# Gated slot attention and an FP4 feed-forward layer on one core: masked copies of levels 3 to 6 issued behind the second weighing of the mixes on GpSimd, and waits dropped that another wait covers

## Chip, cores, metric

One core of one Trainium2 chip runs the whole kernel in one launch. The metric is the device time in microseconds; three runs of the kernel before gave 2529.08, 2529.15 and 2532.68, median 2529.15. Where the text speaks of the profiled execution, that is one further execution, recorded by the hardware profiler.

## What is computed

The input is 8 sequences of 256 tokens with 256 channels. A layer norm goes ahead of each of two blocks with a residual. The first block is gated slot attention with 16 heads of width 128 and 128 slots; the second is a feed-forward layer whose weights are unpacked from 4-bit codes. The attention, per head, is a recurrence over the tokens:

```python
q = short_conv(h @ Wq, cq)
k = short_conv(h @ Wk, ck)
v = short_conv(h @ Wv, cv)
w = short_conv(h @ Ww, cv)
...
def step(carry, xs):
    gt = jnp.exp(g_t)
    bw = b_t[:, :, None] * w_t
    Sk = Sk * gt[:, :, None, :] + k_t[..., :, None] * bw[:, :, None, :]
    Sv = Sv * gt[..., None] + bw[..., None] * v_t[:, :, None, :]
    s = jnp.einsum('bhd,bhdm->bhm', q_t, Sk) * SCALE
    a = jax.nn.softmax(s, axis=-1)
    o_t = jnp.einsum('bhm,bhmd->bhd', a, Sv)
```

Here w is normalised per head, g is a log-sigmoid, b a sigmoid; the result is normalised, gated and projected with Wo.

## The kernel before

A tile is one head with 512 tokens (two sequences); 16 heads by 4 groups make 64 tiles. The recurrence is not run token by token: within 128 tokens the products of the decays are built by doubling, in levels k = 0 to 6 of runs of 2, 4, ... 128 tokens, and a level 7 joins the two halves of a sequence. Each level gives one masked product for the scores and one for the output.

The work is a pipeline of steps, written out by hand for each engine in one function step(engine, a, b, c, d). A step works at once on four tiles: a is the newest (projections, convolution, the first three decay levels), b the one before (levels 3 to 6, the scores), c (softmax weights, the mixes, that is the output's masked products) and d (normalising, gate, projection with Wo, residual). Four steps are unrolled ahead of the loop, the loop over the heads 1 to 15 holds four unrolled steps, and three steps end it. There is no scheduler: the order on each engine is the order of the lines, and engines wait for each other through semaphores with at_least (line 50), which waits until a counter has reached a number. Inside the loop that number depends on the loop's variable, so it stands in a register; different factors of the tile's number need different registers, and working them out is an instruction of the engine's sequencer.

The names that matter, with lines:
- GpSimd: grow(i, k) builds level k+1 of the decays, as two scans (L483, L486), from halves, which ScalarE's keep_half(i, k) (L751) wrote. cut(i, low, high) (L494) multiplies the product of the tile's own queries and keys, a_own, with the masks of levels low to high-1 into a_lev, which TensorE's score(k) (L960) reads. weigh(k) (L503) multiplies the transposed softmax weights eT with level k's decays into eP, which TensorE's mix(k) (L979) reads. r (L514) is the factor of the normalisation of tile d, from ms.
- VectorE: conv (L566) adds the taps of the short convolution; score(k) (L577 for level 0, L582 for the others) weighs TensorE's score of a level, and add (L591) sums them into sT; mix(k) (L603) copies level k of the mix under a mask; ms (L619, L620) are the mean squares that r needs; prods (L629) are four products of the softmax weights with w_tok; mix_own (L634) puts them on the diagonal; resid (L648) adds r times the projected output to the residual.
- ScalarE: conv (L761) is the first tap; turned(k) (L782) copies the transposed level from PSUM to lT; keep_half (L751).
- TensorE: project (L928, for W L923), turn(k) (L945, the transposes of a level), score(k) (L960, for level 7 L965), mix(k) (L979). In a step score(k), turn(k+1) and mix(k) follow each other for k = 0 to 7; the projection Q stands behind mix(1) and waits for VectorE's three tap additions of W.

On VectorE the order around the change is: conv of V, ms, conv of V, prods, mix_own, the zeroing of sT (L639), resid, conv of W (first part), score(0), mix(0), conv of W (two parts), score(1), mix(1) and so on. On GpSimd it is cut(b, 0, 3), cut(b, 3, 7), r, weigh(0), grow(b, 3), weigh(1), weigh(2), grow(b, 4), weigh(3), ... weigh(5), grow(a, 0), rho, weigh(6), weigh(7), grow(a, 1), grow(a, 2).

Of the kernel before, what the change touches and what calls it, by code (L numbers as in the profile page):

```python
# [42 lines left out]
LV = 8  # L43
# [154 lines left out]
def attention(nc, sem, norm, args):  # L198
# [5 lines left out]
    with ctx:  # L204
# [168 lines left out]
        with nc.Block() as block:  # L373
# [55 lines left out]
            def _(pool):  # L429
# [39 lines left out]
                def step(pool, a, b, c, d):  # L469
                    def grow(i, k):  # L470
# [5 lines left out]
                        at_least(pool, keep_done, i.times(7, k + 1))  # L476
                        if k == 0:
                            at_least(pool, tok_full, i.times(1, 1))
                        else:
                            at_least(pool, decay_done, i.times(7, k))  # L480
                            at_least(pool, source_done, i.times(7, k))
# [3 lines left out]
                                           ).then_inc(decay_done, 1)  # L485
# [3 lines left out]
                                           ).then_inc(source_done, 1)  # L489
# [16 lines left out]
                    if b is not None:  # L506
# [3 lines left out]
                        cut(b, 3, 7)  # L510
# [9 lines left out]
                    weigh(1)  # L520
                    weigh(2)
# [24 lines left out]
            def _(dve):  # L546
# [4 lines left out]
                def step(dve, a, b, c, d):  # L551
# [17 lines left out]
                    def score(k):  # L569

                        at_least(dve, x_full, b.times(LV, k + 1))
                        if k < 7:
                            at_least(dve, keep_done, b.times(7, k + 1))
                        else:
                            at_least(dve, decay_done, b.times(7, 7))
# [4 lines left out]
                        if k >= 3:  # L580
                            at_least(dve, add_done, b.times(LV - 1, k - 2))
# [3 lines left out]
                    def add(k):  # L585
# [3 lines left out]
                        else:  # L589
                            at_least(dve, add_done, b.times(LV - 1, k - 1))  # L590
                        dve.tensor_tensor(picked(sT[:, :], k), picked(sT[:, :], k), packed(part[:, k % 2, :], k), ALU.add  # L591
                                          ).then_inc(add_done, 1)
# [121 lines left out]
            def _(act):  # L714
# [18 lines left out]
                def step(act, a, b, c, d):  # L733
# [5 lines left out]
                    def keep_half(i, k):  # L739
# [6 lines left out]
                        else:  # L746
                            at_least(act, decay_done, i.times(7, k))
                            at_least(act, source_done, i.times(7, k))
                        at_least(act, mix_full, i.times(LV, k + 1 - 2 * LV))
                        at_least(act, ep_done, i.times(LV, k + 1 - 2 * LV))  # L750
                        act.activation(packed(half(i, k), k), moved(i, k), ACT.Copy).then_inc(keep_done, 1)  # L751
# [24 lines left out]
                    def turned(k):  # L776
# [3 lines left out]
                        at_least(act, lev_full, b.times(8, k + 1))  # L780
                        at_least(act, x_full, b.times(LV, max(k - 2, 0)))
# [106 lines left out]
            def _(pe):  # L888
# [24 lines left out]
                def step(pe, a, b, c, d):  # L913
# [19 lines left out]
                    def turn(k):  # L933
# [5 lines left out]
                        if k < 7:  # L939
                            at_least(pe, keep_done, b.times(7, k + 1))  # L940
                        else:
                            at_least(pe, source_done, b.times(7, 7))
                        at_least(pe, lev_read, b.times(8, k))
# [447 lines left out]
```

## Time and profile before

| | |
|---|---|
| median of three runs | 2529.15 us |
| the profiled execution | 2530.07 us |
| its span, first to last instruction | 2528.4 us |
| attention loop and its ends | 160 to 2063 us |
| TensorE busy | 2161.5 us, 85% |
| VectorE busy | 1852.5 us, 73% |
| ScalarE busy | 1654.5 us, 65% |
| GpSimd busy | 1444.5 us, 57% |
| masked copies L494, two per tile | 264.5 us |
| GpSimd waiting for ScalarE's halves (L751) | 407.2 us |
| granted clock of TensorE, mean | 0.979 |

An engine's busy time here is that of its data instructions; waits, registers and branches are not in it. In a timeline row the bracket gives how long the engine was idle before and what released it; a row without one followed at once on the row ahead of it. "x2" or "x4" means that so many instructions of one line are shown as one, with the time from the first one's start to the last one's end.

### The profile page before, as it was taken

What the parts mean: (1) busy time and instruction counts of PE and PEld (TensorE: products, weight loads), DVE (VectorE), ACT (ScalarE), POOL (GpSimd) and SP (SyncE); (2) the same over time, 40 slices, a digit from 0 to 9 for tenths busy, and PEclk for the clock granted to TensorE, in tenths of its full rate; (3) what the DMA queues carried; (4) which work ended last, traced back from release to release, by engine and by line L of the source; (5) the groups of instructions that cost most, each with busy time, mean ns of one, the idle gap of its engine ahead of it and who ended that gap; (6) DMA issues with size and microseconds to landing.
All of it is one profiled execution on the core that took longest, in us unless ns stands there. A gap on an engine that the chain in (4) does not pass through costs nothing. (4 is left out here: it accounts for less than half of the span.)

```text
span 2528.4 us, 48369 instructions
## 1 busy us (share of the span) xinstructions
PE 2161.5 (85%) x11776; PEld 1594.1 (63%) x11776; DVE 1852.5 (73%) x4684; ACT 1654.5 (65%) x3946; POOL 1444.5 (57%) x1780
## 2 busy tenths in 40 slices
PE   6788888888888888888888888888888884889999
PEld 4566666666666666666666666666666663555555
DVE  3688888888888888888888888888888885641121
ACT  3777777777777777777777777777777762321111
POOL 2667676666666667676767676767666662110000
PEclk9899999999999999999999999999999996899999
DMA  1000000000000000000000000000000002000000
GB/s 51 1 11 5 11 4 10 4 10 4 10 4 10 4 11 4 11 4 11 4 11 4 11 4 11 4 11 4 11 4 11 4 1 53 1 9 1 8 9 9
DMA packets 50610, 22.43 MB, mean 9 GB/s; under 512 B 18656, under 2 KB 50144, under 8 KB 50400
## 3 DMA queue, kind: packets, MB, share of 16 engines
q1 hardware_dynamic: 50400, 20.55, 3.1%
q14 instruction: 191, 1.56, 0.2%
q8 instruction: 19, 0.31, 0.1%
HBM read 18.44 MB, written 2.10 MB: 8 GB/s over the span
## 5 line engine op out<-in xcount | busy, mean ns | idle before, releaser
L566 DVE SCALAR_TENSOR_TENSOR conv<-pj,taps,conv 128x510 f32<-128x510 f32 (+2 forms) x768 | 577.5, 752 | 79.5 <-ACT conv L761 65.1
L483 POOL TENSOR_TENSOR scan<-halves,scan 128x256 f32<-128x256 f32 x448 | 332.6, 742 | 407.2 <-ACT halves L751 407.2
L960 PE MATMUL xb<-a_lev,lT 128*128 128x128 f32 x1792 | 301.5, 291 | 169.3 <-issue 122.3
L960 PEld LDWEIGHTS xb<-a_lev,lT 128*128 128x128 f32 x1792 | 240.6, 191 | 293.6 <-ACT lT L782 146.9
L928 PE MATMUL pj<-normT,w_in 128*128 128x512 f32 x768 | 372.0, 607 | 41.2 <-DVE conv L566 39.3
L494 POOL TENSOR_TENSOR a_lev<-a_own,masks 128x768 f32<-128x768 f32 (+1 forms) x128 | 264.5, 2086 | 229.5 <-DVE a_own L708 229.5
L503 POOL TENSOR_TENSOR eP<-eT,halves 128x256 f32<-128x256 f32 x448 | 348.2, 783 | 0.2 <-ACT eT L791 0.2
L979 PE MATMUL xb<-eP,halves 128*128 128x128 f32 x1792 | 294.2, 287 | 45.4 <-POOL eP L503 27.3
L486 POOL TENSOR_TENSOR scan<-halves 128x256 f32<-128x256 f32 x448 | 310.3, 693 | 0.0
L751 ACT ACTIVATE halves<-scan 128x512 f32<-128x512 f32 x448 | 298.5, 666 | 1.0 <-POOL scan L486 1.0
L603 DVE COPY_PREDICATED mix_own<-masks,xb 128x256 f32<-128x256 uint32 x448 | 271.1, 605 | 24.1 <-PE xb L979 21.4
L979 PEld LDWEIGHTS xb<-eP,halves 128*128 128x128 f32 x1792 | 237.0, 192 | 79.9 <-DVE mix_own L603 54.2
L761 ACT ACTIVATE conv<-pj,taps 128x512 f32<-128x512 f32 x256 | 173.3, 683 | 161.3 <-PE pj L928 95.5
L582 DVE TENSOR_TENSOR part<-xb,halves 128x256 f32<-128x256 f32 x384 | 160.4, 418 | 92.0 <-PE xb L960 74.4
L928 PEld LDWEIGHTS pj<-normT,w_in 128*128 128x128 f32 x768 | 132.0, 192 | 150.6 <-issue 100.1
L1250 DVE TENSOR_TENSOR inter<-gelu,ffn 128x512 f32<-128x512 f32 x64 | 43.9, 687 | 247.0 <-PE ffn L1333 210.1
L591 DVE TENSOR_TENSOR sT<-sT,part 128x256 f32<-128x256 f32 x448 | 217.6, 486 | 6.6
L782 ACT ACTIVATE lT<-lb 128x256 f32<-128x256 f32 x512 | 193.3, 377 | 40.3 <-PE lb L945 26.8
L1295 ACT ACTIVATE gelu<-ffn 128x512 f32<-128x512 f32 x64 | 38.1, 595 | 237.8 <-PE ffn L1323 237.8
L945 PE MATMUL lb<-ident,halves 128*128 128x128 f32 x896 | 172.2, 274 | 1.5 <-DVE ms L620 1.0
L737 ACT ACT_TABLE_LOAD x128 | 164.2, 1283 | 2.3
L852 ACT ACTIVATE a_own<-sbk,rho 128x128 f32<-128x128 f32 x256 | 73.0, 368 | 107.8 <-PE sbk L1067 107.8
(147 smaller groups left out, 4551.4 us busy)
## 6 DMA issues: line engine op xcount, KB each, us to landing
w_in<-in_L_attn_Ww SPq DMA_DIRECT2D x16, 128.0 KB, 2.2
w_in<-in_L_attn_Wk SPq DMA_DIRECT2D x16, 128.0 KB, 2.2
w_in<-in_L_attn_Wq SPq DMA_DIRECT2D x16, 128.0 KB, 2.2
w_in<-in_L_attn_Wv SPq DMA_DIRECT2D x16, 128.0 KB, 2.2
wo_raw<-in_L_attn_Wo SPq DMA_DIRECT2D x16, 128.0 KB, 2.0
out<-resid SPq DMA_DIRECT2D x4, 512.0 KB, 3.1
resid<-in_L_attn_hidden_states SPq DMA_DIRECT2D x1, 1536.0 KB, 8.2
wf<-in_L_attn_Wf SPq DMA_DIRECT2D x16, 64.0 KB, 1.9
```

What stands on the lines that cost most here:

```text
L483: pool.tensor_tensor(walk(line, 0, (2 * h, P // h), (TT + h, 2), (1, h)), packed(half(i, k)[:, 0:SEQ], k), walk(line, h, (2 * h, P // h), ...
L486: pool.tensor_tensor(walk(line, SEQ, (2 * h, P // h), (TT + h, 2), (1, h)), packed(half(i, k)[:, SEQ:TT], k), walk(half(i, k), 2 * h - 1, ...
L494: pool.tensor_tensor(walk(a_lev[:, low], 0, (NS * P, n), (1, NS * P)), walk(a_own[:, 2], 0, (0, n), (1, NS * P)), walk(masks[:, low, 0], 0 ...
L503: pool.tensor_tensor(packed(eP[:, k, :], k), picked(eT[:, :], k), right(c, k), ALU.mult).then_inc(ep_done, 1)
L566: dve.scalar_tensor_tensor(dst, src, taps[:, n, KW - 1 - back:KW - back], dst, ALU.mult, ALU.add).then_inc(conv_done, 1)
L591: dve.tensor_tensor(picked(sT[:, :], k), picked(sT[:, :], k), packed(part[:, k % 2, :], k), ALU.add).then_inc(add_done, 1)
L603: dve.copy_predicated(picked(mix_own[:, :, :].rearrange("p c q -> p (c q)"), k), mask_all(k).bitcast(U32), packed(xb[1][:, 0:SEQ], k)).the ...
L751: act.activation(packed(half(i, k), k), moved(i, k), ACT.Copy).then_inc(keep_done, 1)
L782: act.activation(lT[:, k % 3].rearrange("p c m -> p (c m)"), lb[:, 0:NS * P], ACT.Copy).then_inc(lev_read, 1)
L928: last = pe.matmul(pj[n % 2][:, :], w_in[:, n, k, :], normT[:, k, cols(a.u, TT)], start=(k == 0), stop=(k == KT - 1))
L960: last = pe.matmul(xb[0][:, cols(n)], lT[:, k % 3, n, :], a_lev[:, k, n, :], start=True, stop=True)
L979: last = pe.matmul(xb[1][:, cols(n)], left(c, k, n if k < 7 else 1 - n), eP[:, k, cols(n)], start=True, stop=True)
```

## The change

On GpSimd cut(b, 3, 7) is no longer issued right behind cut(b, 0, 3), but behind weigh(1), that is behind r, weigh(0), the two scans of grow(b, 3) and weigh(1). The counters keep_done, decay_done and source_done count 8 for a tile instead of 7 (the last level adds 2), as does add_done, so that one register serves several waits. Waits are dropped on VectorE (score), ScalarE (turned, keep_half) and TensorE where another wait covers them; in the parts ahead of the loop and behind it some of them stay, where a tile of the pipeline is missing.

```diff
@@ -473,20 +473,20 @@
                         h = 2 ** k
-                        at_least(pool, keep_done, i.times(7, k + 1))
+                        at_least(pool, keep_done, i.times(LV, k + 1))
                         if k == 0:
...
                         else:
-                            at_least(pool, decay_done, i.times(7, k))
-                            at_least(pool, source_done, i.times(7, k))
+                            at_least(pool, decay_done, i.times(LV, k))
+                            at_least(pool, source_done, i.times(LV, k))
                         line = scan[:, i.u, :]
...
                                            walk(line, h, (2 * h, P // h), (TT - 1, 2), (0, h)), ALU.mult
-                                           ).then_inc(decay_done, 1)
+                                           ).then_inc(decay_done, 2 if k == 6 else 1)
                         pool.tensor_tensor(walk(line, SEQ, (2 * h, P // h), (TT + h, 2), (1, h)),
...
                                            walk(half(i, k), 2 * h - 1, (2 * h, P // h), (1 - 2 * h, 2), (0, h)), ALU.mult
-                                           ).then_inc(source_done, 1)
+                                           ).then_inc(source_done, 2 if k == 6 else 1)
 
@@ -507,7 +507,6 @@
                         cut(b, 0, 3)
-                        cut(b, 3, 7)
                     if d is not None:
@@ -518,6 +517,8 @@
                     weigh(1)
+                    if b is not None:
+                        cut(b, 3, 7)
                     weigh(2)
@@ -569,16 +570,12 @@
                         at_least(dve, x_full, b.times(LV, k + 1))
-                        if k < 7:
-                            at_least(dve, keep_done, b.times(7, k + 1))
-                        else:
-                            at_least(dve, decay_done, b.times(7, 7))
                         if k == 0:
...
                         if k >= 3:
-                            at_least(dve, add_done, b.times(LV - 1, k - 2))
+                            at_least(dve, add_done, b.times(LV, k - 2))
                         dve.tensor_tensor(packed(part[:, k % 2, :], k), packed(xb[0][:, 0:SEQ], k), right(b, k), ALU.mult
@@ -587,9 +584,9 @@
                         else:
-                            at_least(dve, add_done, b.times(LV - 1, k - 1))
+                            at_least(dve, add_done, b.times(LV, k - 1))
                         dve.tensor_tensor(picked(sT[:, :], k), picked(sT[:, :], k), packed(part[:, k % 2, :], k), ALU.add
-                                          ).then_inc(add_done, 1)
+                                          ).then_inc(add_done, 2 if k == 7 else 1)
 
@@ -744,11 +741,12 @@
                         else:
-                            at_least(act, decay_done, i.times(7, k))
-                            at_least(act, source_done, i.times(7, k))
-                        at_least(act, mix_full, i.times(LV, k + 1 - 2 * LV))
-                        at_least(act, ep_done, i.times(LV, k + 1 - 2 * LV))
-                        act.activation(packed(half(i, k), k), moved(i, k), ACT.Copy).then_inc(keep_done, 1)
+                            at_least(act, decay_done, i.times(LV, k))
+                            at_least(act, source_done, i.times(LV, k))
+                        if k < 3 or c is None:
+                            at_least(act, mix_full, i.times(LV, k + 1 - 2 * LV))
+                            at_least(act, ep_done, i.times(LV, k + 1 - 2 * LV))
+                        act.activation(packed(half(i, k), k), moved(i, k), ACT.Copy).then_inc(keep_done, 2 if k == 6 else 1)
 
@@ -777,8 +775,7 @@
                             return
-                        at_least(act, lev_full, b.times(8, k + 1))
-                        at_least(act, x_full, b.times(LV, max(k - 2, 0)))
+                        at_least(act, lev_full, b.times(LV, k + 1))
                         act.activation(lT[:, k % 3].rearrange("p c m -> p (c m)"), lb[:, 0:NS * P], ACT.Copy
@@ -937,10 +934,9 @@
                         if k < 7:
-                            at_least(pe, keep_done, b.times(7, k + 1))
-                        else:
-                            at_least(pe, source_done, b.times(7, 7))
-                        at_least(pe, lev_read, b.times(8, k))
+                            at_least(pe, keep_done, b.times(LV, k + 1))
+                        else:
+                            at_least(pe, source_done, b.times(LV, LV))
                         for n in range(NS):
@@ -949,13 +945,14 @@
                             return
-                        at_least(pe, lev_read, b.times(8, k + 1))
+                        at_least(pe, lev_read, b.times(LV, k + 1))
                         if k == 0:
...
                         if k < 7:
-                            at_least(pe, cut_done, b.times(2, 1 if k < 3 else 2))
+                            if k in (0, 3):
+                                at_least(pe, cut_done, b.times(2, 1 if k < 3 else 2))
                             for n in range(NS):
@@ -982,9 +979,10 @@
 
-                        at_least(pe, add_done, c.times(LV - 1, LV - 1))
+                        at_least(pe, add_done, c.times(LV, LV))
                         at_least(pe, own_read, c.upto(2))
-                        at_least(pe, et_read, c.times(1))
+                        if isinstance(c.g, int):
+                            at_least(pe, et_read, c.times(1))
                         for ch in range(NC):
@@ -1006,7 +1004,6 @@
                         at_least(pe, osq_done, d.times(1, 1))
-                        at_least(pe, lev_read, 8 * d.upto(2))
                         at_least(pe, den_ready, d.times(1, 1))
@@ -1045,7 +1042,8 @@
 
-                            at_least(pe, f_read, a.times(1, 1))
+                            if c is None:
+                                at_least(pe, f_read, a.times(1, 1))
                             at_least(pe, gate_read, a.times(1, -1))
@@ -1053,7 +1051,8 @@
 
-                            at_least(pe, gate_read, b.times(1))
+                            if a is None:
+                                at_least(pe, gate_read, b.times(1))
                             at_least(pe, tok_read, b.upto(2))
@@ -1067,7 +1066,8 @@
                             at_least(pe, vt_read, a.times(1))
-                            at_least(pe, tok_read, a.times(1, 1))
+                            if b is None:
+                                at_least(pe, tok_read, a.times(1, 1))
                             for s in range(NS):
@@ -1075,8 +1075,6 @@
                         at_least(pe, mix_read, c.times(LV, LV - 1))
-                        at_least(pe, vt_read, c.times(1, 1))
-                        at_least(pe, og_done, c.times(1))
                         pe.matmul(ob[:, cols(0)], v_rho[:, c.u % 2, 1, :], backwards(mix_own[:, 1, :], P), start=True, stop=True)
```

## Rows read from the trace of the kernel before

**Rows 1.** timeline of GpSimd: start, duration, instruction, [idle before]; masked copies of three tiles

```profile
1018.02 4.13 POOL L494 TENSOR_TENSOR a_lev<-a_own,masks 128x768 f32<-128x768 f32 x2 [3.64 <-DVE a_own L708]
...
1049.41 4.13 POOL L494 TENSOR_TENSOR a_lev<-a_own,masks 128x768 f32<-128x768 f32 x2 [3.77 <-DVE a_own L708]
...
1082.35 4.14 POOL L494 TENSOR_TENSOR a_lev<-a_own,masks 128x768 f32<-128x768 f32 x2 [3.59 <-DVE a_own L708]
```

**Rows 2.** timeline of TensorE, a step inside the four, gate to first mix

```profile
1023.98 1.02 PE L1039 MATMUL fb<-g1T,wg 128*128 128x512 f32 x2
1025.03 0.71 PE L960 MATMUL xb<-a_lev,lT 128*128 128x128 f32 x4
...
1025.79 0.61 PE L979 MATMUL xb<-eP,halves 128*128 128x128 f32 x4
```

**Rows 3.** timeline of VectorE, the same step, products to first mix

```profile
1020.90 1.41 DVE L629 SCALAR_TENSOR_TENSOR prods<-e,w_tok 128x128 f32<-128x128 f32 x1
...
1023.99 1.59 DVE L648 SCALAR_TENSOR_TENSOR resid<-xb,r,resid 128x256 f32<-128x256 f32 x4
...
1026.14 0.63 DVE L577 TENSOR_TENSOR sT<-xb,halves 128x256 f32<-128x256 f32 x1
1026.60 1.30 DVE L603 COPY_PREDICATED mix_own<-masks,xb 128x256 f32<-128x256 uint32 x1
```

**Rows 4.** timelines of ScalarE and VectorE, step with the loop's return

```profile
1050.08 1.27 ACT L761 ACTIVATE conv<-pj,taps 128x512 f32<-128x512 f32 x2 [1.31 <-issue]
...
1051.85 1.53 DVE L566 SCALAR_TENSOR_TENSOR conv<-pj,taps,conv 128x510 f32<-128x510 f32 x2 [2.61 <-ACT conv L761]
...
1054.09 0.28 DVE L629 SCALAR_TENSOR_TENSOR prods<-e,w_tok 128x128 f32<-128x128 f32 x1
...
1054.72 0.88 DVE L629 SCALAR_TENSOR_TENSOR prods<-e,w_tok 128x128 f32<-128x128 f32 x1
...
1056.99 1.59 DVE L648 SCALAR_TENSOR_TENSOR resid<-xb,r,resid 128x256 f32<-128x256 f32 x4
```

**Rows 5.** timelines of TensorE and VectorE, a mix and its copy, twice

```profile
1073.41 0.71 PE L979 MATMUL xb<-eP,halves 128*128 128x128 f32 x4 [0.49 <-POOL eP L503]
...
1074.31 0.46 DVE L603 COPY_PREDICATED mix_own<-masks,xb 128x256 f32<-128x256 uint32 x1 [0.66 <-PE xb L979]
...
1090.01 0.66 PE L979 MATMUL xb<-eP,halves 128*128 128x128 f32 x4
...
1090.93 1.31 DVE L603 COPY_PREDICATED mix_own<-masks,xb 128x256 f32<-128x256 uint32 x1
```

**Rows 6.** groups by form: busy time, mean ns; copies of four levels

```profile
L494 POOL TENSOR_TENSOR a_lev<-a_own,masks 128x1024 f32<-128x1024 f32 x64 | 150.9, 2358 | 0.0
```

**Rows 7.** timeline of GpSimd, both kinds of steps

```profile
1030.45 0.63 POOL L483 TENSOR_TENSOR scan<-halves,scan 128x256 f32<-128x256 f32 x1 [1.55 <-ACT halves L751]
...
1053.69 1.01 POOL L514 TENSOR_TENSOR r<-ms,minus_half 128x4 f32<-128x4 f32 x1
...
1057.17 1.43 POOL L503 TENSOR_TENSOR eP<-eT,halves 128x256 f32<-128x256 f32 x2
```

**Rows 8.** timeline of ScalarE, keep_half that follows grow(b, 4), both kinds of steps

```profile
1029.76 0.61 ACT L751 ACTIVATE halves<-scan 128x512 f32<-128x512 f32 x1
...
1062.77 0.61 ACT L751 ACTIVATE halves<-scan 128x512 f32<-128x512 f32 x1
```

**Rows 9.** instructions of the loop's line, one return: ns, first and last start (q: sequencer)

```profile
L366 PEldq COMPARE_BRANCH  x1: 207/207/207, 1041.9 to 1041.9; - x1
L366 PEldq FUSED_REGOPS  x1: 59/59/59, 1042.2 to 1042.2; - x1
...
L366 DVEq COMPARE_BRANCH  x1: 62/62/62, 1048.9 to 1048.9; - x1
...
L366 DVEq FUSED_REGOPS  x1: 74/74/74, 1051.7 to 1051.7; - x1
```

**Rows 10.** DMA queues during one pass of the loop, 1018.02 to 1144.9 us

```profile
q14 instruction: 12, 0.10, 0.3%
```

## The prediction

> **What bounds the kernel now.** I read these views in this order: the page's busy shares and groups of lines, then GpSimd's timeline over some tiles, then the timelines of TensorE, VectorE and ScalarE inside two of the steps, then the sequencers' rows at the loop's return. GpSimd begins one pair of masked copies per tile, so the distance of two pairs is a step: 31.39 us for a step inside the unrolled four, 32.94 us for the one in which the loop returns [rows 1]. The loop makes 15 passes of four steps, three of the first kind and one of the second, so 0.1 us in every step is 6 us of the whole, and the return's extra 1.55 us is 23 us of it.
>
> Inside a step the reader should look for rows without an idle bracket, since these follow at once on their engine. TensorE runs so from the gate's product through the first score to the first mix [rows 2]. VectorE runs so through the residual update and the first score to the first copy of a mix [rows 3]. Behind this copy come two parts of the convolution of W that release the Q projection, and from there the rest of the step hangs. So two chains meet at the first mix's copy (L603): TensorE's, and VectorE's that begins at the products of L629. GpSimd enters on the VectorE chain through one row: the first product takes 1.41 us [rows 3], where in the step with the return it takes 0.28 [rows 4]. It ends at 1022.31, just as the pair of copies does (1018.02 + 4.13 = 1022.15 [rows 1]). A second place where GpSimd releases TensorE is the seventh weighing, late in the step [rows 5]; the change leaves that stretch in its order.
>
> **The change, part by part.** *The move.* cut(b, 3, 7) is one instruction of 2.36 us [rows 6]; it leaves the place behind cut(b, 0, 3) and goes behind weigh(1). Nothing is added or dropped on GpSimd but this place: r, weigh(0), grow(b, 3) and weigh(1) come up to 2.36 us sooner, and nothing behind weigh(1) on GpSimd can come sooner. No DMA moves, and SP's queue isn't touched.
>
> What VectorE gains: in a step of the first kind r now waits for ms instead of for the copies, as it already does in the step with the return. There r begins 0.40 us before the first product (1053.69 against 1054.09) [rows 4, 7]. The phases of the two kinds of steps would then be alike, so I take the products' stretch from there: first product to residual 2.90 us (1056.99 - 1054.09), against 3.09 us now (1023.99 - 1020.90) [rows 3, 4]. The block of 1.13 us doesn't go away: weigh(0) and grow(b, 3) now run beside the fourth product, which takes 0.88 us for 0.28 in the step with the return [rows 4]. Left of it is 0.19 us.
>
> What of the 0.19 reaches the step's end: the first mix's copy begins 0.20 us after its matmuls end in one step (1025.79 + 0.61 = 1026.40 to 1026.60) [rows 2, 3] and 0.26 in another (1090.01 + 0.66 = 1090.67 to 1090.93) [rows 5]. Where VectorE is idle and only waits for such matmuls the distance is 0.19 (1073.41 + 0.71 = 1074.12 to 1074.31, after 0.66 of idleness) [rows 5]. So the copy can come sooner by 0.01 and 0.07 before TensorE holds it. Bounds: 0 (TensorE holds it already) to 0.19 a step. I take 0.01 for one of the three steps and 0.07 for two, nearest to these rows: 15 x 0.15 = 2.2 us, from a bound of 0 to 15 x 3 x 0.19 = 8.6 us. In the step with the return nothing is gained, as its r waits for ms today.
>
> The Trainium skill says in "SBUF — State Buffer", section "Who interferes with whom", that a VectorE instruction with two SBUF inputs contends with a GpSimd instruction that reads SBUF, and that one with at most one SBUF input doesn't. The first product [rows 3] agrees. By it the copies cost VectorE nothing in their new place, as the residual update, the first score and the first mix's copy each read one operand from PSUM, and the sum would be the same 2.2 us.
>
> What the move costs GpSimd: its order behind weigh(1). In a step of the first kind r would begin at 1020.90 - 0.40 = 1020.50; from r to weigh(1) are 3.48 us (1057.17 - 1053.69), weigh(1) takes 0.72 (half of 1.43) [rows 7], so the copies run from 1024.70 to 1027.06. Then come weigh(2) with 0.72 and grow(b, 4) with two scans of 0.63 [rows 7], ending at 1029.04. Now grow(b, 4) ends at 1030.45 - 1.55 - 0.72 = 1028.18 [rows 7], so it is 0.9 us later. ScalarE takes its result at 1029.76, behind other work of its own and without idling [rows 8]: 0.72 us are left. In the step with the return the same reckoning is 1057.17 + 0.72 + 2.36 + 0.72 + 1.26 = 1062.23 against 1062.77 [rows 7, 8]: 0.54 us left. After that GpSimd idles 1.55 us for ScalarE [rows 7], so it is back in step. The second and third weighings are wanted by TensorE after the first two scores, the copies of levels 3 to 6 at the fourth score, later still. What hides this cost is thus ScalarE's own queue; when that cover is gone, the excess adds to the step.
>
> *Counting by eight, shared registers, waits dropped.* These remove sequencer work and no data work. VectorE loses seven such instructions a step, TensorE and ScalarE some 17 to 20 by my count of the code. I cost them at nothing: dropped waits stand on events that came earlier, and where the path crosses an engine the last wait is kept (the mixes' copies, the Q projection, the seventh weighing's matmuls are untouched by it). Bounds: 0 to 0.08 us for a wait that stood behind the last one on the path, the estimate being the difference of hops on the path (0.26 against 0.19 [rows 5]); two such in each of 60 steps would be 9.6 us. A loss is not excluded where the loop's code comes to lie otherwise; that is a rival below.
>
> **Sum.** The profiled execution took 2530.07 us, 0.9 above the median of 2529.15. 2530.07 - 2.2 - 0 = 2527.8 for that run; the same subtraction from the median gives 2526.9, and I predict 2527. By the bounds this case spans 2520 to 2530.
>
> **The rivals.** *One, the loop's return becomes cheap.* After its branch VectorE issues nothing for 2.8 us (1048.9 to 1051.7), while TensorE resumes after 0.3 (1041.9 to 1042.2) [rows 9], and in each pass 12 instruction packets arrive [rows 10]. If a shorter loop body stayed in the engine, the pause would go. For it: the body becomes shorter on both engines that pause. Against it: VectorE loses only some 28 instructions a pass, and a threshold isn't seen in these rows. For VectorE alone: ScalarE's first piece ends at about 1050.08 + 0.64 = 1050.72 and VectorE starts on it at 1051.85 [rows 4], so 1.1 us x 15 = 16 us, 2513. For both engines 1.55 x 15 = 23 us, 2506.
>
> The Trainium skill's "Runtime: NRT & Kernel Launch", section "Instruction fetch mechanics", gives 512 instructions for most engines and 2048 for TensorE, which speaks for this rival; it also says that a taken branch out of the current two-page window has to fetch, which speaks against it. By the second rule the return costs what it costs now, and the sum stays at 2527; the 2.8 us of VectorE agrees with a fetch at the branch.
>
> *Two, the return becomes dearer (slower).* The code before the loop is shortened too, so the loop's first instructions come to lie elsewhere. If the first packet after the branch then holds only the last few instructions before a packet's end, VectorE has to wait for a second one. It decides when the first packet is used up before the second is there. The price lies between 0 and one more pause of 2.8 us; the middle, 1.4 us x 15, is 21 us: 2548.
>
> *Three, grow(b, 4) comes late (slower).* The 0.54 us of slack is used up, if the copies in their new place take over 0.54 us longer or if r and the first weighing slip. Each 0.3 us of excess in 60 steps is 18 us: 2545. Against it: nothing in the new place reads two operands of SBUF on VectorE.
>
> *Four, the dropped waits pay on the path*: 2.2 + 9.6 = 12 us, 2517. Against it: the last waits are kept.
>
> **How the numbers follow.** Chances: the forecast 0.56, of which 0.46 within 0.2% and 0.10 below it; rival one 0.20; two 0.10; three 0.08; four 0.06. A measurement of this kernel can tell about 0.2%, 5 us, from no change. Faster: 0.10 + 0.20 + 0.06 = 0.36; same 0.46; slower 0.18. The range must reach VectorE's cheaper return and the late grow: 2510 to 2546; it leaves out both engines' cheap return and most of rival two.
>
> **What would show it.** Right: the first product 0.28 us and the fourth stretched; r at 0.17 to 0.4 us before the first product in all steps; the copies of 2.36 us beside the first score and mix; the first mix's copy 0.19 us behind its matmuls; 12 instruction packets a pass and the pause of 2.8 us as before. Wrong: fewer packets or a shorter pause (one), a second pause of VectorE soon after the return (two), an idle bracket of ScalarE at L751 released by L486 (three). If the first mix's copy comes over 0.1 us sooner after the step's start, TensorE wasn't holding it.

## The result and the profile after

The changed kernel takes 2549.45 us (median of four runs, 2547.03 to 2551.13), the kernel before 2529.98 in the same measurement (four runs): a ratio of 1.0073 with a 95% interval of 1.0061 to 1.0085. It is slower by 0.7%, outside the predicted range, and on the side to which 0.18 was given, though by neither of the two rivals that made up this chance. The profiled execution took 2547.92 us (span 2546.2), 17.9 more than that of before.

The time sits in one step of four. GpSimd's timeline of the changed kernel, first copies of a tile, answers to [rows 1] (start, duration, instruction, idle before):

```profile
995.99 1.82 POOL L494 TENSOR_TENSOR a_lev<-a_own,masks 128x768 f32<-128x768 f32 x1 [3.61 <-DVE a_own L705]
...
1027.25 1.82 POOL L494 TENSOR_TENSOR a_lev<-a_own,masks 128x768 f32<-128x768 f32 x1 [3.68 <-DVE a_own L705]
...
1059.86 1.81 POOL L494 TENSOR_TENSOR a_lev<-a_own,masks 128x768 f32<-128x768 f32 x1 [3.70 <-DVE a_own L705]
...
1092.69 1.82 POOL L494 TENSOR_TENSOR a_lev<-a_own,masks 128x768 f32<-128x768 f32 x1 [3.53 <-DVE a_own L705]
```

From 995.99 to 1027.25 are 31.26 us, as before; from 1027.25 to 1059.86 are 32.61, where [rows 1] have 31.39; the step with the return has 32.83 against 32.94. The step of 32.6 us is the last of the four unrolled ones, in pass after pass: 1.2 us x 14, and 0.6 in the first pass (31.99 for 31.42), is 17.4 of the 17.9 us.

VectorE in this step, ms to residual update, answers to [rows 3]:

```profile
1029.39 0.15 DVE L617 TENSOR_SCALAR ms<-lb 128x2 f32<-128x2 f32 x1
1029.82 0.74 DVE L567 SCALAR_TENSOR_TENSOR conv<-pj,taps,conv 128x506 f32<-128x506 f32 x1 [0.28 <-issue]
1030.48 0.28 DVE L626 SCALAR_TENSOR_TENSOR prods<-e,w_tok 128x128 f32<-128x128 f32 x1
...
1030.69 0.93 DVE L626 SCALAR_TENSOR_TENSOR prods<-e,w_tok 128x128 f32<-128x128 f32 x1
...
1031.55 0.74 DVE L626 SCALAR_TENSOR_TENSOR prods<-e,w_tok 128x128 f32<-128x128 f32 x1
...
1032.22 0.75 DVE L626 SCALAR_TENSOR_TENSOR prods<-e,w_tok 128x128 f32<-128x128 f32 x1
...
1033.01 1.11 DVE L631 TENSOR_TENSOR mix_own<-ident,own_mix 128x512 f32<-128x512 f32 x1
...
1034.44 1.58 DVE L645 SCALAR_TENSOR_TENSOR resid<-xb,r,resid 128x256 f32<-128x256 f32 x4
```

and GpSimd beside it answers to [rows 7]:

```profile
1029.70 1.01 POOL L513 TENSOR_TENSOR r<-ms,minus_half 128x4 f32<-128x4 f32 x1 [0.63 <-DVE ms L617]
1030.68 0.79 POOL L503 TENSOR_TENSOR eP<-eT,halves 128x256 f32<-128x256 f32 x1
1031.43 0.72 POOL L483 TENSOR_TENSOR scan<-halves,scan 128x256 f32<-128x256 f32 x1
1032.11 0.71 POOL L486 TENSOR_TENSOR scan<-halves 128x256 f32<-128x256 f32 x1
1032.78 0.79 POOL L503 TENSOR_TENSOR eP<-eT,halves 128x256 f32<-128x256 f32 x1
1033.53 2.80 POOL L494 TENSOR_TENSOR a_lev<-a_own,masks 128x1024 f32<-128x1024 f32 x1
```

Two things are to be seen. Ahead of the last tap of V (1029.82) VectorE waits 0.28 us for nothing that the profile shows, where in the other steps it follows at once on ms. So the first product stands 0.78 us behind r (1030.48 - 1029.70) instead of 0.40 as in [rows 4, 7], and from the second product on each meets one instruction of GpSimd: 0.93, 0.74 and 0.75 us for 0.28, then 1.11 for mix_own. From the first product to the residual update are 3.96 us. In the step before it, where no pause stands, only the fourth product is stretched, and the same distance is 2.91 us, what the prediction took from the step with the return:

```profile
998.93 0.28 DVE L626 SCALAR_TENSOR_TENSOR prods<-e,w_tok 128x128 f32<-128x128 f32 x1
...
999.56 0.88 DVE L626 SCALAR_TENSOR_TENSOR prods<-e,w_tok 128x128 f32<-128x128 f32 x1
...
1001.84 1.59 DVE L645 SCALAR_TENSOR_TENSOR resid<-xb,r,resid 128x256 f32<-128x256 f32 x4
```

TensorE pays for it (gate product, first score and first mix, answers to [rows 2]):

```profile
1033.21 1.02 PE L1036 MATMUL fb<-g1T,wg 128*128 128x512 f32 x2
1035.47 0.71 PE L957 MATMUL xb<-a_lev,lT 128*128 128x128 f32 x4 [1.24 <-DVE resid L645]
...
1036.23 0.61 PE L976 MATMUL xb<-eP,halves 128*128 128x128 f32 x4
```

The first score now waits 1.24 us for the residual update. The return itself is as before (instructions of the loop's line, VectorE's sequencer: ns, start; answers to [rows 9]), with one instruction packet less in a pass (DMA queues of the pass from 1018.02 to 1145.9 us, answers to [rows 10]):

```profile
L366 DVEq COMPARE_BRANCH  x1: 63/63/63, 1059.3 to 1059.3; - x1
...
L366 DVEq FUSED_REGOPS  x1: 74/74/74, 1062.1 to 1062.1; - x1
```

```profile
q14 instruction: 11, 0.09, 0.2%
```

VectorE still issues nothing for 2.8 us (1059.3 to 1062.1); neither rival on the return came true.

### The profile page after: what moved, and what is told of

It reads as the page before. It is cut to its first block and busy times, and to the rows that moved or that the text cites. A ratio compares the mean times of both kernels' runs of the same rounds, so it can differ in the third digit from the quotient of the medians.

```text
span 2546.2 us, 45558 instructions
## 1 busy us (share of the span) xinstructions
PE 2158.2 (85%) x11776; PEld 1597.5 (63%) x11776; DVE 1848.3 (73%) x4684; ACT 1653.2 (65%) x3946; POOL 1456.9 (57%) x1780
## 3 DMA queue, kind: packets, MB, share of 16 engines
q14 instruction: 176, 1.44, 0.2%
## 5 line engine op out<-in xcount | busy, mean ns | idle before, releaser
L494 POOL TENSOR_TENSOR a_lev<-a_own,masks 128x768 f32<-128x768 f32 (+1 forms) x128 | 273.4, 2136 | 227.7 <-DVE a_own L705 227.7
L503 POOL TENSOR_TENSOR eP<-eT,halves 128x256 f32<-128x256 f32 x448 | 333.5, 745 | 0.2 <-ACT eT L788 0.2
L486 POOL TENSOR_TENSOR scan<-halves 128x256 f32<-128x256 f32 x448 | 326.4, 729 | 0.0
L588 DVE TENSOR_TENSOR sT<-sT,part 128x256 f32<-128x256 f32 x448 | 204.9, 457 | 8.5
```

Source lines behind the costliest of these rows:

```text
L486: pool.tensor_tensor(walk(line, SEQ, (2 * h, P // h), (TT + h, 2), (1, h)), packed(half(i, k)[:, SEQ:TT], k), walk(half(i, k), 2 * h - 1, ...
L494: pool.tensor_tensor(walk(a_lev[:, low], 0, (NS * P, n), (1, NS * P)), walk(a_own[:, 2], 0, (0, n), (1, NS * P)), walk(masks[:, low, 0], 0 ...
L503: pool.tensor_tensor(packed(eP[:, k, :], k), picked(eT[:, :], k), right(c, k), ALU.mult).then_inc(ep_done, 1)
```

## The experiments

Theory A: a short pause of VectorE's instruction stream, at a border in its code that the shorter code puts behind ms in the last step, makes the products meet weigh(0), grow(b, 3) and weigh(1); it needs the move, by which these stand there, and the shorter code together. Rival B: the move alone costs the time. Rival C: the shorter code alone costs it. The steps' lengths are differences of GpSimd's first copies in one pass of the profiled execution, in the order of the loop (the step with the return, then the three others):

| run | median us | ratio to before, 95% interval | return, 2nd, 3rd, last step, us |
|---|---|---|---|
| before | 2529.98 | | 32.9, 31.2, 31.3, 31.4 |
| the change | 2549.45 | 1.0073 (1.0061 to 1.0085) | 32.8, 31.3, 31.2, 32.6 |
| e1, the move alone | 2522.80 | 0.9974 (0.9964 to 0.9984) | 32.9, 31.1, 31.2, 31.2 |
| e2, the shorter code alone | 2534.49 | 1.0010 (0.9997 to 1.0022) | 32.8, 31.3, 31.4, 31.4 |
| e3, change, 3 memsets ahead | 2525.74 | 0.9984 (0.9974 to 0.9994) | 32.8, 31.3, 31.2, 31.2 |
| e4, change, delay in each step | 2571.64 | 1.0165 (1.0145 to 1.0185) | 33.5, 32.0, 32.0, 31.9 |
| e5, change, 1 memset ahead | 2531.14 | 1.0004 (0.9994 to 1.0014) | 32.8, 31.2, 31.2, 31.5 |
| e6, change, 128 memsets ahead | 2549.69 | 1.0082 (1.0066 to 1.0099) | 32.8, 31.3, 31.2, 32.6 |
| e7, change, weigh(0) held | 2558.86 | 1.0125 (1.0108 to 1.0142) | 32.3, 31.6, 31.6, 31.6 |
| e8, move, weigh(0) held | 2542.43 | 1.0046 (1.0030 to 1.0063) | 32.8, 31.5, 31.6, 31.6 |
| e9, before, delay in each step | 2545.33 | 1.0063 (1.0045 to 1.0081) | 33.6, 31.3, 31.3, 31.4 |
| e10, copies behind weigh(3) | 2580.95 | 1.0206 (1.0172 to 1.0240) | 33.4, 31.7, 31.8, 32.9 |
| e11, the same, weigh(0) held | 2576.98 | 1.0182 (1.0164 to 1.0200) | 32.9, 31.7, 31.8, 33.8 |
| e12, e11 with the shorter code | 2572.78 | 1.0169 (1.0151 to 1.0187) | 32.8, 31.7, 31.7, 31.6 |

The kernel before was run again beside each set: 2528.99 (e1 to e4), 2530.02 (e5 to e8) and 2532.14 us (e9 to e12, where one run of the seven took 5404.81). In e4, e7, e8 and e10 to e12 one pass differs from another, as TensorE's granted clock falls in some of them (see e7): the row of e4, e7 and e12 is a pass without such a fall, the last steps of e10 and e11 in the table hold one (without it they take 31.8 and 31.7 us), and e8's return takes 32.5 to 32.6 us in most passes.

### e1 and e2: one half of the change each

e1 is the kernel before with the move alone:

```diff
                         cut(b, 0, 3)
-                        cut(b, 3, 7)
...
                     weigh(1)
+                    if b is not None:
+                        cut(b, 3, 7)
                     weigh(2)
```

> Only the move of the copies, with all waits and counts as in the kernel before. Theory A (a short pause of VectorE's instruction stream, which the shorter code puts behind ms in the last of the four steps, makes the four products meet one GpSimd instruction each; it needs the move and the shorter code together): no pause stands there, all three steps without the return keep 31.2 to 31.4 us, 2527 to 2531 us. Rival B (the move by itself costs the time): the last of the four steps at 32.6 us, about 2548 us. Rival C (the dropped waits and the new counts by themselves cost the time): 2527 to 2531 us, as in A.

Measured: 0.9974, faster by 0.26%; B falls. TensorE and VectorE of e1 in the last step, gate product to first mix and its copy:

```profile
1025.66 1.02 PE L1040 MATMUL fb<-g1T,wg 128*128 128x512 f32 x2
1026.52 0.71 PE L961 MATMUL xb<-a_lev,lT 128*128 128x128 f32 x4
...
1027.29 0.61 PE L980 MATMUL xb<-eP,halves 128*128 128x128 f32 x4
```

```profile
1022.57 0.28 DVE L630 SCALAR_TENSOR_TENSOR prods<-e,w_tok 128x128 f32<-128x128 f32 x1
...
1025.48 1.59 DVE L649 SCALAR_TENSOR_TENSOR resid<-xb,r,resid 128x256 f32<-128x256 f32 x4
...
1028.10 1.30 DVE L604 COPY_PREDICATED mix_own<-masks,xb 128x256 f32<-128x256 uint32 x1
```

From the first product to the residual update are 2.91 us, as forecast. What the forecast had not: the first score follows the gate product's start by 0.86 us (1025.66 to 1026.52), where [rows 2] have 1.05 (1023.98 to 1025.03). Before, the first score had waited 0.19 us for the residual update; the gate product's row of 1.02 us, an end that is modelled, hid it. That 0.86 is the gate product's own is seen in e7, where the first score follows it by as much (1035.03 to 1035.89) though the residual update begins 1.63 us ahead (1034.26).

The profiled execution of e1 took 2532.88 us, 10 more than its median. From the first pass to the last (14 passes) it is 5.4 us shorter than that of the kernel before (1770.8 for 1776.2); what makes it long lies ahead of these passes (4.4) and behind them (3.7).

e2 is the changed kernel with the one edit undone:

```diff
                         cut(b, 0, 3)
+                        cut(b, 3, 7)
...
                     weigh(1)
-                    if b is not None:
-                        cut(b, 3, 7)
                     weigh(2)
```

> Only the shorter code (counts by eight, dropped waits), with the copies of levels 3 to 6 at their old place. Theory A: the pause of some 0.34 us is there behind ms in the last step, but VectorE's first product is blocked by the copies until they end anyway, so the step stays at 31.3 to 31.4 us: 2526 to 2531 us. Rival B: 2526 to 2531 us. Rival C: the last step at 32.6 us, about 2548 us.

Measured: 1.0010, no difference that the interval shows; C falls. (Its median lies 5.5 us above that of the kernel before, but a pass of its loop takes 126.9 us, 1306.50 to 1433.37, for 126.8, 1176.29 to 1303.12.) VectorE of e2 in the last step:

```profile
1023.92 0.74 DVE L566 SCALAR_TENSOR_TENSOR conv<-pj,taps,conv 128x506 f32<-128x506 f32 x1 [0.28 <-issue]
1024.58 1.05 DVE L625 SCALAR_TENSOR_TENSOR prods<-e,w_tok 128x128 f32<-128x128 f32 x1
...
1027.32 1.59 DVE L644 SCALAR_TENSOR_TENSOR resid<-xb,r,resid 128x256 f32<-128x256 f32 x4
```

The pause is there (0.28), and the first product is then blocked for less, 1.05 us. The copies begin at 1021.35 in this step; the residual update follows 5.97 us later (1027.32), as in the kernel before (1023.99 - 1018.02 [rows 1, 3]). The block had swallowed the pause. So each half is harmless, and only both together cost.

### e3, e5 and e6: moving the border

Three kernels add memsets of one column each to VectorE ahead of the loop, three, one and 128 of them (the 128 at the very start):

```diff
+        idle = sb("idle", [P, 3])
...
                 dve.wait_ge(const_ready, 1)
+                for n in range(3):
+                    dve.memset(idle[:, n:n + 1], 0.0)
```

> The changed kernel, with three tiny memsets on VectorE ahead of the first step, so that the loop's code on VectorE lies three instructions later and the border that comes behind ms in the last step falls ahead of VectorE's wait for the mean squares, where it idles 0.6 us. Theory A: the pause hides in that wait, the last step is back at 31.2 to 31.4 us from 32.6, 2528 to 2532 us. Rivals B and C: the step keeps 32.6 us, 2547 to 2550 us.

> The changed kernel with one tiny memset on VectorE ahead of the first step instead of three: the border in VectorE's code then falls between the two instructions that make ms, that is behind the wait for their input, where nothing hides it, but ahead of what releases GpSimd's r. Theory A (the pause costs because GpSimd's r runs on without it, so that the products come too late against weigh(0)): r and the products are both late by 0.34 us, the products keep their distance to r, the last step is 31.2 to 31.6 us instead of 32.6, 2525 to 2532 us. Rival D (a pause behind that wait costs 1.3 us wherever it stands, by delaying VectorE's chain as such): the last step at 32.6 us, 2546 to 2551 us.

> The changed kernel with 128 tiny memsets at the very start of VectorE's program, where it waits for the input. If the borders lie every 128 instructions (8 KB packets of 64 bytes an instruction), the loop lies to them as it does without the memsets: theory A expects the last step at 32.6 us again, 2546 to 2554 us. If it was not the place of the borders that the three memsets changed, but their presence or a tile more in SBUF, the last step is 31.2 us as with three of them, 2524 to 2532 us.

With three memsets the pause is gone from the products' way and the time is 2525.74 us, 24 less than the change (first copies of e3, GpSimd; 31.18 us apart):

```profile
1018.08 1.81 POOL L495 TENSOR_TENSOR a_lev<-a_own,masks 128x768 f32<-128x768 f32 x1 [3.68 <-DVE a_own L708]
...
1049.26 1.81 POOL L495 TENSOR_TENSOR a_lev<-a_own,masks 128x768 f32<-128x768 f32 x1 [3.69 <-DVE a_own L708]
```

With one memset the pause stands between the two instructions that make ms, and r waits with VectorE (VectorE and GpSimd of e5):

```profile
1020.66 0.16 DVE L620 TENSOR_SCALAR ms<-lb 128x2 f32<-128x2 f32 x1 [0.23 <-issue]
...
1021.44 0.28 DVE L629 SCALAR_TENSOR_TENSOR prods<-e,w_tok 128x128 f32<-128x128 f32 x1
...
1022.07 0.87 DVE L629 SCALAR_TENSOR_TENSOR prods<-e,w_tok 128x128 f32<-128x128 f32 x1
...
1024.34 1.59 DVE L648 SCALAR_TENSOR_TENSOR resid<-xb,r,resid 128x256 f32<-128x256 f32 x4
```

```profile
1020.99 1.01 POOL L514 TENSOR_TENSOR r<-ms,minus_half 128x4 f32<-128x4 f32 x1 [0.97 <-DVE ms L620]
```

The products stand 0.45 us behind r, only the fourth is stretched, first product to residual update 2.90 us, and the step is 31.54 us for 31.18 in e3: the pause costs about 0.35 us there, itself, where it costs 1.4 behind ms. Rival D falls. With 128 memsets all is as in the change, the pause and the second product (VectorE of e6):

```profile
1028.49 0.93 DVE L629 SCALAR_TENSOR_TENSOR prods<-e,w_tok 128x128 f32<-128x128 f32 x1
```

So the place of the borders repeats after 128 instructions of VectorE, which fits the instruction packets of the page, 176 with 1.44 MB, 8 KB each. The times of these packets (queue q14) tie the pause to them: in four passes of the change that were read, one packet moves 0.6 to 0.9 us after the pause's end (at 1158.4 in the second, where the tap starts at 1157.77), in e2 and e6 0.6 us and in e5 0.7 us after it. In e3 it moves at 1019.1, 1.0 us ahead of ms, and in this step of the kernel before and of e1 none moves near ms. So the pause goes with a border between packets. What VectorE waits for in it is not shown, as no packet moves within any of these four pauses of the change.

### e4 and e9: a delay of the same size in every step

```diff
+                    if c is not None:
+                        at_least(dve, idle_done, c.times(1))
+                        dve.memset(idle[:, :], 0.0).then_inc(idle_done, 1)
                     tap_back(b, V, 3)
```

> The changed kernel, with a memset of 128x384 on VectorE (some 0.35 to 0.4 us) between ms and the last tap of V in every step that has a tile c, with a counter of its own. Theory A: a delay of this size makes the products of every step meet weigh(0), grow(b, 3) and weigh(1) one after the other, so each of the steps of 31.25 us becomes 32.4 to 32.8 us and the one with the return grows by about as much: 3 x 15 x 1.2 = 54 us more, 2590 to 2610 us. Rivals B and C: a delay adds at most itself, 0.4 x 60 = 24 us, 2550 to 2574 us.

> The kernel before, with the memset of 128x384 on VectorE between ms and the last tap of V in every step, as in e4. Theory A: in the three steps without the return the first product is held by the copies until they end anyway, so the delay is swallowed there: 31.2 to 31.5 us. In the step with the return the products meet weigh(0) and grow(b, 3) one instruction sooner in the row, as in e4: 1.1 to 1.3 us more, 15 x 1.2 = 18 us, 2540 to 2552 us. Rival D (a delay costs itself and no more, wherever the copies are): 0.3 x 60 = 18 us spread evenly, 31.7 us in the steps without the return.

VectorE of e4 in the third step of a pass:

```profile
1009.29 0.28 DVE L630 SCALAR_TENSOR_TENSOR prods<-e,w_tok 128x128 f32<-128x128 f32 x1
...
1009.70 0.87 DVE L630 SCALAR_TENSOR_TENSOR prods<-e,w_tok 128x128 f32<-128x128 f32 x1
...
1010.51 0.74 DVE L630 SCALAR_TENSOR_TENSOR prods<-e,w_tok 128x128 f32<-128x128 f32 x1
...
1012.65 1.58 DVE L649 SCALAR_TENSOR_TENSOR resid<-xb,r,resid 128x256 f32<-128x256 f32 x4
```

The expectation of e4 missed: 2571.64 for 2590 to 2610. The first product stands 0.71 us behind r (which begins at 1008.58), 0.07 less than in the change, and this lets the second slip through ahead of weigh(0): two products are stretched instead of three, 3.36 us for 3.96. A delay of 0.3 us costs 0.7 a step here. The two added instructions a step also took the pause out of the last step (31.9 us, as the others). Against e3, the change without the pause, it is 46 us, of which some 4 are falls of TensorE's clock in seven passes (34.1 us for 33.5 in the step with the return), for a delay that is 0.3 x 60 = 18 by itself: more than twice, but not the fourfold of the change's last step. The cost comes in stairs of one blocked product.

e9 came as expected: 2545.33 us, the three steps at 31.3 to 31.4 us in spite of the delay, the step with the return at 33.6 to 33.9 for 32.9. The first products of e9 in a step without the return, and the third and fourth in one with it:

```profile
1026.11 1.13 DVE L633 SCALAR_TENSOR_TENSOR prods<-e,w_tok 128x128 f32<-128x128 f32 x1
...
1059.67 0.88 DVE L633 SCALAR_TENSOR_TENSOR prods<-e,w_tok 128x128 f32<-128x128 f32 x1
...
1060.48 0.74 DVE L633 SCALAR_TENSOR_TENSOR prods<-e,w_tok 128x128 f32<-128x128 f32 x1
```

### e7, e8 and e10 to e12: taking the meeting away

```diff
+                    if c is not None:
+                        at_least(pool, diag_done, c.times(1, 1))
                     weigh(0)
```

> The changed kernel, with one wait more on GpSimd: weigh(0) waits until VectorE's products and mix_own are done (diag_done). The pause stays where it is, the meeting of the two engines is taken away. Theory A: the products take 0.28 us each in all steps, the last step falls from 32.6 to 31.2 to 31.5 us, 2522 to 2531 us; weigh(0) starts some 1 us later, of which GpSimd's slack of 0.5 to 0.7 us ahead of ScalarE's keep_half may be used up. Rival D: the pause still costs, 2546 to 2551 us.

> The move alone, with all waits as before, and the same wait of weigh(0) for diag_done on GpSimd. By theory A the products no longer meet GpSimd in any step; the residual update comes 0.9 us sooner, but TensorE's gate product holds the first score from there on, so little or nothing is gained over the move alone: 0 to 0.1 us a step, 2517 to 2524 us beside 2522.8. If the wait makes grow(b, 4) late, up to 0.5 us a step are lost: up to 2552 us.

The products are whole again and the pause costs nothing in their stretch (VectorE of e7, last step):

```profile
1031.13 0.16 DVE L618 SCALAR_TENSOR_TENSOR ms<-lb,den_eps 128x2 f32<-128x2 f32 x1 [0.63 <-PE lb L1013]
...
1031.64 0.74 DVE L569 SCALAR_TENSOR_TENSOR conv<-pj,taps,conv 128x506 f32<-128x506 f32 x1 [0.28 <-issue]
...
1034.26 1.60 DVE L647 SCALAR_TENSOR_TENSOR resid<-xb,r,resid 128x256 f32<-128x256 f32 x4
...
1037.35 1.29 DVE L602 COPY_PREDICATED mix_own<-masks,xb 128x256 f32<-128x256 uint32 x1 [0.19 <-PE xb L978]
```

From ms to the first mix's copy are 6.22 us (1031.13 to 1037.35); in the next step but one, which has no pause, VectorE's rows give 6.22 as well (1096.32 to 1102.54). That is what A says. But the wait makes GpSimd late. ScalarE waits for grow(b, 4), as the prediction's third rival had it:

```profile
1041.18 0.63 ACT L751 ACTIVATE halves<-scan 128x512 f32<-128x512 f32 x1 [0.58 <-POOL scan L486]
```

The steps become 31.6 us, and the one with the return falls to 32.3. A pass without a fall of the clock takes 127.1 us (1733.15 to 1860.26), less than the change's 127.9 (1732.78 to 1860.72). What puts e7's profiled execution behind the change is another cause: in nine of its passes, the one of these rows among them, one step has 32.8 to 33.8 us, as TensorE's granted clock falls to half late in it (stretches of 1 us: busy us and instructions of PE, PEld, DVE, ACT, POOL, then the granted clock):

```profile
1052.00:1053.00 1.00, 1.00 (x7) 1.00 (x6) 0.74 (x2) 0.38 (x1) 1.00 (x2) 0.50 0.00 0
...
1055.00:1056.00 1.00, 1.00 (x11) 0.99 (x9) 0.67 (x2) 1.00 (x6) 0.00 (x0) 1.00 0.00 0
```

e8 has the same in some of its passes (33.3 us in the last step of one). Both expectations missed, as the late scan was priced too low and the clock not at all.

e10 to e12 move the copies on, behind weigh(3), e11 and e12 with the wait as well:

```diff
                     weigh(3)
+                    if b is not None:
+                        cut(b, 3, 7)
                     grow(b, 5)
```

> All waits as in the kernel before; the copies of levels 3 to 6 are moved behind weigh(3) instead of weigh(1), into the time in which GpSimd idles for ScalarE. TensorE wants them at the fourth score, some 14.5 us after the start of the first copies, and they would end some 12 us after it. Theory A: as the move behind weigh(1) alone, since what counts is that they are gone from their old place: 2519 to 2526 us. Rival three of the prediction turned to grow(b, 5): it comes some 0.3 us later and holds ScalarE, up to 0.3 us a step more: up to 2540 us.

> As the run before, and weigh(0) waits for diag_done. The products meet GpSimd in no step, and grow(b, 4) is no longer behind the copies. Theory A: nothing is lost in the steps without the return (31.1 to 31.3 us), and the one with the return, where the first score waits for the residual update, falls from 32.9 to 32.3 us as in e7: 9 us less than the move alone, 2510 to 2519 us. If grow(b, 5) comes late, 0.1 to 0.4 us a step are lost: 2520 to 2540 us.

> The same two edits on the changed kernel, whose pause behind ms in the last step stays. Theory A: without the meeting the pause costs nothing, as TensorE's gate product holds the first score longer: the last step at 31.1 to 31.4 us, in all 2510 to 2522 us. Rival D: the last step at 32.5 us or more, 2532 to 2545 us.

All three are slower by 1.7 to 2.1%, and all three expectations missed. The scan behind the copies (GpSimd of e10) begins 12.93 us after the first copies (1005.40), in e1 12.25 (1031.95 - 1019.70), without an idle time ahead of it:

```profile
1018.33 0.63 POOL L483 TENSOR_TENSOR scan<-halves,scan 128x256 f32<-128x256 f32 x1
```

Every step without the return is longer by 0.5 to 0.6 us than in e1, and TensorE's clock falls here too (0.50 from 1060 to 1062 us), in most passes; the two together make the loss. How the 0.7 us of the scan becomes the 0.5 of the step was not followed row by row.

On the pause itself e12 bears A out: the 0.28 us stand ahead of its last tap of V (1164.63), the products behind it are whole, and its last step takes 31.6 us where the clock holds, as e11's without a pause takes 31.7. Rival D had at least 32.5. The lowest median of all is e1's, with e3's interval overlapping it.

## Why the prediction was wrong

*The move* was right in sign and mechanism and too small in size. Forecast were 2.2 us less, measured with e1 are 6.2 (2528.99 to 2522.80), inside the bound of 8.6. The term that was mis-sized: "sooner by 0.01 and 0.07 before TensorE holds it", read from rows without an idle bracket. The rows of matmuls end late by the model, so 0.19 us of waiting for the residual update were covered. The 2.90 us from first product to residual update held to 0.01, and TensorE did come sooner by the 0.19 (1.05 to 0.86).

*The shorter code*, "I cost them at nothing", is the step that failed, and with it the sum, which adds the two parts as if they didn't act on each other: alone they make 6.2 us less (e1) and no change that the interval shows (e2), together 19.5 us more. As work the shorter code is worth nothing (e2: 1.0010), as forecast. But it moves the borders in VectorE's code: 2549.45 with one border behind ms against 2525.74 with three memsets, 24 us. Rival two, a border between packets that comes to lie badly, was nearest, but at the wrong place: it looked for the border behind the return's branch only, and priced it by the return's 2.8 us. It stood in the last step, and its price came from the products' meeting with GpSimd.

*What was not priced* is how the two parts act on each other. The prediction took the products' stretch as 2.90 us whenever r waits for ms. That holds while the first product is 0.40 us behind r. weigh(0) begins 0.98 us behind r (1030.68 - 1029.70) and whole products 0.21 us apart, so that three pass before it. At 0.71 us two pass (e4), at 0.78 in the change only one, as the second begins with weigh(0) (1030.69 and 1030.68). The one more that is stretched costs 0.45 us (3.36 - 2.91) and then 0.60 (3.96 - 3.36). The copies at their old place had been a buffer: what came late by 0.3 us found VectorE blocked anyway (e2, e9). The move took this slack away, and the shorter code brought something late.

The Trainium skill's rule in "SBUF — State Buffer", section "Who interferes with whom", agrees with the rows: products and mix_own, with two operands in SBUF, are stretched, the residual update, scores and copies of mixes are not (1.58 to 1.60 us for the residual update in the rows above). The prediction used the rule for the copies' new place only. That GpSimd's instructions behind r stretch the fourth product it took from a row, for one distance from r, and didn't ask what another distance would do.

*Rival one* (a cheap return): 11 packets a pass for 12, and a pause of 2.8 us as before. *Rival three* (a late grow): not in the change, where the last step's slack held, though its copies took 2.80 us for 2.36, but in e7 with 0.58 us. *Rival four*: e2 shows no gain. VectorE's idle time ahead of a part of the score is 0.09 us shorter (1.04 for 1.13 us in e3 and e1), but the steps aren't (31.27, 31.24 and 31.18 us in e3, 31.11, 31.17 and 31.21 in e1). Its bound had a slip: 0.26 - 0.19 is 0.07 and not 0.08, so 8.4 us and not 9.6.

## What to carry to other kernels

Before a block is moved off an engine, ask what else it holds back: a late neighbour that it swallowed will show when it is gone. Where short instructions of two engines run side by side and stretch each other, the distance of their first ones decides how many meet, so price a slip of 0.1 us in stairs. When instructions are dropped from a loop near its code's borders, look for idle times put down to "issue" in the new profile, and shift the code by a few instructions as a test. Look at the granted clock of every step before a longer one is put down to the edit.

## What was not expected of the hardware

The borders in VectorE's code repeat after 128 instructions (e6); the one behind ms costs 0.28 us of idleness in the row and delays what follows by 0.35 us. The Trainium skill's "Runtime: NRT & Kernel Launch", section "Instruction fetch mechanics", has blocks of 16 KiB, 256 instructions, and calls their crossing mostly hidden; here the step is half of that (e6), and the crossing is hidden ahead of a wait (e3) or by a longer block behind it (e2), but not in the change. Three memsets of one column, ahead of the loop, are worth 24 us of 2549.

TensorE's granted clock, 1.00 through the change's loop, fell to 0.50 (1.2 for 2.4 GHz) for 3 to 4 us in steps of e4, e7, e8 and e10 to e12. In the step of e7 TensorE had been idle for 1.12 us ahead of the seventh score just before. But it was idle for as long in steps of e7 whose clock held (ahead of 1147.28), and for 1.08 us in the change. What sets the fall off is not shown. In e7 it costs a step 1.2 to 2.2 us, more than the 0.4 us of the late scan.
